# Rotary products from one projection, with DMAs between partitions for the rest

## Chip, cores and metric

One core of a Trainium2 chip. Time is device microseconds of one launch of the whole kernel; the change touches the attention stage, which is most of it.

## What is computed

A transformer layer in float32 over x of 16 sequences x 512 tokens x 256: attention (16 heads of 64, latents of 128, rotary embedding) and, beside it, a mixture of 8 experts to which each token is assigned by a balanced routing. Cut to the lines that matter here:

```python
c_q = h @ w_down_q.T;  c_kv = h @ w_down_kv.T
q = (c_q @ w_up_q.T).reshape(b, s, H, DH).transpose(0, 2, 1, 3)    # k, v alike from c_kv
e, o = (xr[..., 0::2], xr[..., 1::2])                              # for q and for k
rot = jnp.stack([e * cos - o * sin, e * sin + o * cos], axis=-1).reshape(xr.shape)
attn = jax.nn.softmax(einsum(q, k) * scale);  out = einsum(attn, v) @ w_out.T + residual
```

So neighbouring channels e and o are rotated against each other. [...]

## The kernel before

Three stages follow each other: layer norm (with the experts' scores), attention, experts. Attention handles the 16 sequences in a loop over pairs of sequences (even, odd), the last two written out. Within a sequence it takes the heads in 8 pairs; p is the pair in the sequence, g the pair over all. All engines run the same loop, each its own instruction stream, tied by semaphores. For pair p the body does four things at once: scores, exponentials and products with V of pair p; the row maxima of pair p + 1; the projections and rotations of pair p + 2; and one step of the experts' routing, which needs a sum over partitions in a part of the pairs (13 of the 16 of two sequences, none in the last two).

Precision: products need more than one pass of the fast float32 format, so a value is split in a rounded part and a rest. `qC` holds the rounded queries of a head in its own 64 partitions and again in the other 64, where they meet the rest of the keys; `kA` holds rounded keys and rest, `kB` the rounded keys once more, in partitions 0 to 63, for the rest of the queries in `qD`.

The path of a projection, with lines:

- PE, `project` (L471): three matmuls into the one PSUM buffer `xb` (L436 to L438). The weights are there twice, as they are and with neighbouring columns swapped; so there are four of these per pair: qA, qB (swapped), kA, kB.
- DVE, `rotate` (L872, instruction L878): xb times the cosine (A) or the signed sine (B) into `rot`. The buffer xb is shared with the denominators (`den_rows`) and the routing sum (`total` L544, `take_total`); its uses are numbered by `x_order`.
- GpSimd, `sum_q` and `sum_k` (L998, L1005): A + B into `qr`, `kr`. Its other work in a pair: `q_rest` (L991) and two sums of exponentials (`add_half`, L1012).
- ScalarE, `rounded` (L653): per head two casts of the queries (L661, L662: own half and other half) and one of the keys (L665), which signals `hi_ready`; `rounded_k` (L667): two casts into kB. Then come the four exponentials (L678).
- DVE, `k_rest` (L861) and `q_rest` (L866): the rests.
- PE and DVE, the maxima: PE writes two 128x512 tiles into the buffer `mb` (`maxima`, L496), DVE reduces them (`reduce`, L870), four times per pair, then PE transposes the result (L501) and DVE spreads it (`row_maxima`, L884).

The order in each queue is written out by hand. PE in one pair: scores 0, 1, maxima 0, qA, maxima 1, scores 2, qB, maxima 2, scores 3, kA, routing sum, maxima 3, kB, transposition; in the fifth and sixth pair the next sequence's transpositions and latents; three products with V (L524), denominators (L534), the fourth product. After the eighth pair come the output projection and the next sequence's V (ScalarE copies it out, L688). DVE in one pair: a routing step, k_rest twice, q_rest, den_rows, reduce 0, qA, reciprocals, reduce 1, normalise, qB, reduce 2, kA, take_total, reduce 3, kB, row_maxima, a routing step.

SP's queue does four things per sequence: it loads z of the next sequence, then the residual rows into the same tile, waits for out_done, and stores.

Of the kernel before, what the change touches and what calls it, by code (L numbers as in the profile page):

```python
# [7 lines left out]
F32 = mybir.dt.float32  # L8
# [10 lines left out]
H = 16  # L19
# [16 lines left out]
def layer_norm_stage(nc, t, a, B):  # L36
# [8 lines left out]
    with ExitStack() as c:  # L45
# [3 lines left out]
        for n in (*(f"{w}{k}" for w in ("x_loaded", "stored") for k in range(4)), "stats_ready", "aggr_ready", "rows_ready", "z_ready", "base_ready",  # L49
# [16 lines left out]
               (("wq", [P, 2, H * DH]), ("wk", [P, 2, H * DH]), ("wv", [P, H * DH]), ("wd", [P, KD, 2, L]))}  # L66
# [5 lines left out]
            (t["cos"][:], a["cos"]), (t["sin"][:], a["sin"]), (t["own"][:], a["own_tile"]),  # L72
# [179 lines left out]
def attention_stage(nc, t, a, B):  # L252
# [18 lines left out]
    with ExitStack() as c:  # L271
# [6 lines left out]
        wq, wk, wv, wd, wo, cos, sin, own, gb = [t[n] for n in ("wq", "wk", "wv", "wd", "wo", "cos", "sin", "own", "gb")]  # L278
# [5 lines left out]
        rot = sb("rot", [P, 4, S])  # L284
# [43 lines left out]
        hi_ready, kb_ready = sem("hi_ready"), sem("kb_ready")  # L328
# [29 lines left out]
        def x_order(kind):  # L358

            order = []  # L360
            for p in range(PAIRS):
                ahead = p + 2 < PAIRS or kind != "odd_last"
                order += [(w, p + 2) for w in ("qA", "qB", "kA")] if ahead else []
                order += [("total", p)] if kind in TOTALS and TOTALS[kind] + p < SUMS else []
                order += [("kB", p + 2)] if ahead else []
# [14 lines left out]
        def x_uses(i, odd, last):  # L380

            before = 8 + (X_EVEN + X_ODD) * i + ((X_EVEN_LAST if last else X_EVEN) if odd else 0)
            return before, ("odd" if odd else "even") + ("_last" if last else "")
# [15 lines left out]
        WHAT = {"qA": (wq, 0, 0), "qB": (wq, 1, 0), "kA": (wk, 0, 1), "kB": (wk, 1, 1)}  # L399
# [4 lines left out]
        def _(sp):  # L404
            def load_z(b):
                sp.dma_start(zr[:], t["rows_by_seq"][b][:, :, 0:D]).then_inc(z_loaded, 16)

            def body(i, odd, last_two):
                b, last = 2 * i + odd, last_two and odd == 1
                if not last:  # L410

                    sp.wait_ge(res_stored, 16 * b + STORED0)
                    sp.sem_inc(reload, 1)
                    load_z(b + 1)

                    sp.wait_ge(ring_full, ring_at(b, "z") + 1)
                else:
                    sp.wait_ge(res_stored, 16 * b + STORED0)
                sp.sem_inc(reload, 1)
                sp.dma_start(zr[:], t["rows_by_seq"][b][:, :, D:2 * D]).then_inc(res_loaded, 16)  # L420
# [5 lines left out]
            sp.sem_inc(res_stored, STORED0)  # L426
            each_pair(sp, body)
# [3 lines left out]
        def _(pe):  # L431
# [39 lines left out]
            def project(n, what, p, seq):  # L471
# [3 lines left out]
                if p % PAIRS == 0 and what == "qA":  # L475
                    pe.wait_ge(clo_ready, seq + 1)
                    pe.wait_ge(chi_ready, seq + 1)
                w, swap, which = WHAT[what]
                cols = slice((p % PAIRS) * P, (p % PAIRS + 1) * P)
                mm3(xb[:], [w[:, i, swap, cols] for i in range(2)], [cl[:, i, which] for i in range(2)],  # L480
                    True, True).then_inc(x_full, 1)

            def maxima(g, p, j, b=None):
# [19 lines left out]
            def scores(b, g, p, kt):  # L503
# [3 lines left out]
                if kt == 0:  # L507
                    pe.wait_ge(m_rows, g + 1)
                    pe.wait_ge(qlo_ready, 2 * g + 2)
                    pe.wait_ge(kb_ready, g + 1)  # L510
# [51 lines left out]
            def body(i, odd, last_two):  # L562
# [3 lines left out]
                for p in range(PAIRS):  # L566
# [25 lines left out]
                    proj("kB")  # L592
# [22 lines left out]
            for p in range(2):  # L615
                for j, what in enumerate(("qA", "qB", "kA", "kB")):
                    project(4 * p + j if p + j else None, what, p, 0)
# [6 lines left out]
        def _(act):  # L624
# [28 lines left out]
            def rounded(g, p, head, ring_done):  # L653

                par, s = p % 2, slice(head * DH, (head + 1) * DH)
                o = slice((1 - head) * DH, (2 - head) * DH)
# [5 lines left out]
                A.copy(qC[o, par, head], qr[s])  # L662
# [3 lines left out]

            def rounded_k(p):  # L667
                par = p % 2
                for head in range(2):
                    last = A.copy(kB[0:DH, par, head], kr[head * DH:(head + 1) * DH])  # L670
                last.then_inc(kb_ready, 1)
# [8 lines left out]
            def body(i, odd, last_two):  # L680
# [8 lines left out]
                for p in range(PAIRS):  # L689
# [3 lines left out]
                    if nxt:  # L693
                        rounded(g + 1, p + 1, 0, done)
                        rounded(g + 1, p + 1, 1, None)
                        rounded_k(p + 1)
# [6 lines left out]
                    if p == 5 and not last:  # L703
                        latent(b + 1, ring_at(b, "c"), x_at(xs, ("kB", PAIRS - 1)) + 1)
# [6 lines left out]
            rounded_k(0)  # L711
# [3 lines left out]
        def _(dve):  # L715
# [156 lines left out]
            def rotate(n, what, g):  # L872

                dve.wait_ge(x_full, n + 1)
                q = what[0] == "q"
# [603 lines left out]
```

## Time and profile before

| | |
|---|---|
| runs of the kernel | 3391.04 us median of 3 (3381.88 to 3404.98) |
| the profiled execution | 3401.81 us, span 3400.0 us, mean granted clock 0.954 |
| PE busy | 2886.4 us (85%), 12466 instructions |
| DVE busy | 2308.9 us (68%), 3526 |
| ScalarE busy | 1463.6 us (43%), 1959 |
| GpSimd busy | 1518.0 us (45%), 945 |
| DMA | 100.81 MB, mean 30 GB/s |

Shares are averages over the whole span. PE is TensorE's matmuls, DVE VectorE, ACT ScalarE, POOL GpSimd. Matmuls overlap, so their starts tell more than their durations. In brackets behind a row stands how long the engine was idle before it and what ended that. The clock is the share of TensorE's full speed that was granted: 1.00 is 2.4 GHz, 0.50 is 1.2 GHz.

### The profile page before, as it was taken

The page shows a single profiled execution, that of the slowest core. Times are in us where ns is not written, and L with a number is a line of the kernel's source. Part 1 is how long each engine was busy: PE and PEld are TensorE (multiplying, and loading weights), DVE is VectorE, ACT ScalarE, POOL GpSimd, SP SyncE. Part 2 cuts the span into 40 slices and gives each one's busy share as a digit, 9 for nine tenths or more (in the row PEclk, how much of TensorE's full clock was granted, in tenths as well). Part 3 has the DMA queues.
Part 4 walks back from the last instruction along what each step waited for, and adds up shares of the span by engine and source line. Part 5 has one row for each costly group of instructions (what it writes and reads, how often), then busy time and mean ns, then how long its engine had stood idle before and what let it go on. Part 6 is the DMA issues. An engine that isn't in the chain of part 4 may idle for free. (4 is left out here: it accounts for less than half of the span.)

```text
span 3400.0 us, 40779 instructions
## 1 busy us (share of the span) xinstructions
PE 2886.4 (85%) x12466; PEld 1801.7 (53%) x12466; DVE 2308.9 (68%) x3526; ACT 1463.6 (43%) x1959; POOL 1518.0 (45%) x945
## 2 busy tenths in 40 slices
PE   4578888888888888888888888888888998598887
PEld 1244545454545454545454545454545454477777
DVE  4468686868686858685868586868686757265665
ACT  3445454535454545454535354545444544122322
POOL 2135353435353535343535343535343757444543
PEclk8789999999999999999999999999999999799999
DMA  6300000000000000000000000000000000323231
GB/s 229 136 1 7 13 7 14 7 13 7 14 7 13 7 14 7 13 7 14 7 13 7 14 7 13 7 14 7 13 7 13 7 13 1 96 83 108 82 109 38
DMA packets 77829, 100.81 MB, mean 30 GB/s; under 512 B 16689, under 2 KB 60593, under 8 KB 77361
## 3 DMA queue, kind: packets, MB, share of 16 engines
q1 hardware_dynamic: 67248, 72.97, 6.6%
q0 software_dynamic: 10368, 25.21, 2.3%
q8 instruction: 109, 1.79, 0.2%
q14 instruction: 104, 0.84, 0.1%
HBM read 64.57 MB, written 33.59 MB: 29 GB/s over the span
## 5 line engine op out<-in xcount | busy, mean ns | idle before, releaser
L1012 POOL TENSOR_TENSOR at_halves<-at_probs 128x1024 f32<-128x1024 f32 x256 | 608.4, 2377 | 546.6 <-ACT at_probs L678 393.6
L678 ACT ACTIVATE at_probs<-at_ring 128x1024 f32<-128x1024 f32 x512 | 511.8, 1023 | 645.1 <-PE at_ring L514 645.1
L870 DVE TENSOR_REDUCE at_mx<-at_maxima 128x2 f32<-128x1024 f32 x512 | 618.8, 1209 | 110.8 <-PE at_maxima L496 110.6
L524 PE MATMUL at_out<-at_probs,at_V 128*64 128x512 f32 x2048 | 507.3, 618 | 0.0
L496 PE MATMUL at_maxima<-at_kA,at_qC 128*128 128x512 f32 x1024 | 374.7, 448 | 155.8 <-DVE at_mx L870 127.8
L513 PE MATMUL at_ring<-at_qC,at_kA 128*128 128x512 f32 x1024 | 430.3, 420 | 0.8 <-ACT at_V L688 0.3
L514 PE MATMUL at_ring<-at_qD,at_kB 72*128 72x512 f32 x1024 | 414.1, 404 | 0.0
L991 POOL TENSOR_TENSOR at_qD<-at_qr,at_qC 64x512 fp32r<-64x512 f32 x128 | 184.6, 1442 | 461.6 <-ACT at_kA L665 461.4
L861 DVE TENSOR_TENSOR at_kA<-at_kr,at_kA 64x512 fp32r<-64x512 f32 x256 | 193.1, 754 | 245.4 <-ACT at_kA L665 227.2
L496 PEld LDWEIGHTS at_maxima<-at_kA,at_qC 128*128 128x128 f32 x1024 | 171.4, 198 | 294.4 <-DVE at_mx L870 165.3
L998 POOL TENSOR_TENSOR at_qr<-at_rot 128x512 f32<-128x512 f32 x128 | 164.2, 1283 | 285.7 <-DVE at_rot L878 285.7
L513 PEld LDWEIGHTS at_ring<-at_qC,at_kA 128*128 128x128 f32 x1024 | 201.0, 196 | 146.2 <-issue 96.8
L524 PEld LDWEIGHTS at_out<-at_probs,at_V 128*64 128x64 f32 x2048 | 139.8, 141 | 250.6 <-issue 233.5
L665 ACT CAST at_kA<-at_kr 64x512 fp32r<-64x512 f32 x256 | 157.9, 617 | 264.8 <-POOL at_kr L1005 262.8
L1253 PE MATMUL ff_ps_o<-ff_w,ff_hh 128*128 128x256 f32 x1536 | 210.3, 288 | 39.8 <-DVE ff_hh L1331 39.8
L534 PE MATMUL at_mixed<-at_halves,ones 128*64 128x512 f32 x1024 | 241.6, 592 | 0.0
L688 ACT COPY at_V<-at_ring 128x1024 f32<-128x1024 f32 x64 | 64.9, 1014 | 388.7 <-PE at_ring L438 388.7
L1253 PEld LDWEIGHTS ff_ps_o<-ff_w,ff_hh 128*128 128x128 f32 x1536 | 201.8, 192 | 55.8 <-DVE ff_hh L1331 48.0
L557 PE MATMUL at_maxima<-at_wo,at_oT 128*128 128x256 f32 x1024 | 225.3, 381 | 0.0
L514 PEld LDWEIGHTS at_ring<-at_qD,at_kB 72*128 72x128 f32 x1024 | 200.3, 196 | 41.1
L878 DVE TENSOR_TENSOR at_rot<-at_mixed,at_cos 128x512 f32<-128x512 f32 x256 | 177.0, 691 | 55.7 <-PE at_mixed L438 50.1
L557 PEld LDWEIGHTS at_maxima<-at_wo,at_oT 128*128 128x128 f32 x1024 | 193.2, 190 | 38.6 <-issue 13.0
(165 smaller groups left out, 4836.2 us busy)
## 6 DMA issues: line engine op xcount, KB each, us to landing
rows_scratch<-ln_zb SPq DMA_DIRECT2D x16, 1024.0 KB, 8.6
at_zr<-rows_scratch SPq DMA_DIRECT2D x32, 512.0 KB, 3.4
ff_raw<-in_w SPq DMA_DIRECT2D x16, 1024.0 KB, 8.2
ln_x<-in_x SPq DMA_DIRECT2D x16, 512.0 KB, 3.4
rows_scratch<-at_zr SPq DMA_DIRECT2D x16, 512.0 KB, 3.1
raw_wq<-in_wq SPq DMA_DIRECT2D x1, 1024.0 KB
raw_wk<-in_wk SPq DMA_DIRECT2D x1, 1024.0 KB
at_wo<-in_woT SPq DMA_DIRECT2D x1, 1024.0 KB
```

The costliest lines, as they stand in the source:

```text
L496: last = T.matmul(mb[:, i], qC[:, par, head, q * P:(q + 1) * P], kA[:, par, head], start=True, stop=True)
L513: T.matmul(slot[:, head], kA[:, par, head, keys], qC[:, par, head], start=True, stop=False)
L514: last = T.matmul(slot[:, head], kB[0:DH + MROWS, par, head, keys], qD[0:DH + MROWS, par, head], start=False, stop=True)
L524: last = T.matmul(po[head * DH:(head + 1) * DH], V[:, kt, h * DH:(h + 1) * DH], probs[:, p % 2, kt, head], start=(kt == 0), stop=(kt == TQ ...
L534: last = T.matmul(xb[head * DH:(head + 1) * DH], t["ones"][:, 0:DH], halves[:, half, head], start=(half == 0), stop=(half == 1))
L557: last = T.matmul(mb[:, q // 2, (q % 2) * D:(q % 2 + 1) * D], oT[:, p, q * P:(q + 1) * P], wo[:, p], start=(p == 0 and q % 2 == 0), stop=( ...
L678: A.activation(probs[:, p % 2, kt], ring[ring_local(b, "S", p, kt) % 2][:], ACT.Exp, scale=SCALE).then_inc(ring_read, 1)
L861: V_.tensor_tensor(kA[o, par, head], kr[s], kA[s, par, head].bitcast(F32), ALU.subtract).then_inc(alo_ready, 1)
L870: V_.tensor_reduce(mx[:, 2 * j:2 * j + 2], mb[:], AX.X, ALU.max, negate=True).then_inc(m_read, 1)
L991: G.tensor_tensor(qD[0:DH, p % 2, 0], qr[0:DH], qC[0:DH, p % 2, 0].bitcast(F32), ALU.subtract).then_inc(qlo_ready, 1)
L1012: G.tensor_tensor(halves[:, half], probs[:, p % 2, 2 * half], probs[:, p % 2, 2 * half + 1], ALU.add).then_inc(halves_added, 1)
L1253: last = T.matmul(acc(q), xx, ww, start=(f == 0 and m == 0 and q % 2 == 0), stop=(f == NF - 1 and m == 2), skip_group_check=True)
```

## The change

1. The swapped copies of the weights are gone, and with them qB and kB: one projection for q, one for k. `project` runs twice per pair instead of four times, six matmuls instead of twelve.
2. `rotate` multiplies the one projection by cosine and sine in a single instruction of 128x1024, the PSUM buffer read twice. The sine's sign sits on the other partition of a pair than before.
3. Two DMAs per projection, on SP's queue, move the sine products from even to odd partitions and back into `crossed`; each is 64 rows of 2 KB. GpSimd waits for them and adds.
4. ScalarE no longer writes the second copy of the rounded queries (L662) nor kB (L670). Two DMAs per head on SP's queue copy them; PE waits for the first before a head's maxima and for the second before a pair's scores.
5. The order changes on PE and DVE: k is projected and multiplied before reduce 2 and no longer after it; no projection stands between maxima 2 and the transposition.
6. SP's queue now issues eight more DMAs per pair, each behind its waits; the loads of z and of the residual stand in the first and the sixth pair, behind that pair's DMAs.

```diff
-        WHAT = {"qA": (wq, 0, 0), "qB": (wq, 1, 0), "kA": (wk, 0, 1), "kB": (wk, 1, 1)}
+        WHAT = {"q": (wq, 0), "k": (wk, 1)}
...
+            def cross(n, what, g):
+                w, done, summed = (0, q_crossed, qr_ready) if what == "q" else (1, k_crossed, kr_ready)
+                sp.wait_ge(x_read, n + 1)
...
+                    sp.wait_ge(summed, g)
...
+                sp.dma_start(crossed[0::2, w], rot[1::2, w, 1]).then_inc(done, 16)
+                sp.dma_start(crossed[1::2, w], rot[0::2, w, 1]).then_inc(done, 16)
+
+            def stack(g, p, head):
...
+                    sp.wait_ge(q_stacked[head], 16 * g)
...
+                    sp.wait_ge(k_stacked[head], 16 * g)
...
+                sp.wait_ge(hi_ready, 2 * g + head + 1)
...
+                sp.dma_start(qC[o, par, head].bitcast(F32), qC[s, par, head].bitcast(F32)).then_inc(q_stacked[head], 16)
+                sp.dma_start(kB[0:DH, par, head].bitcast(F32), kA[s, par, head].bitcast(F32)).then_inc(k_stacked[head], 16)
...
+                for p in range(PAIRS):
+                    g = PAIRS * b + p
+                    if not last or p + 1 < PAIRS:
+                        for head in range(2):
+                            stack(g + 1, p + 1, head)
+                    if not last or p + 2 < PAIRS:
+                        for what in ("q", "k"):
+                            cross(x_at(xs, (what, p + 2)), what, g + 2)
...
                 if j % 2 == 0:
                     pe.wait_ge(alo_ready, 2 * g + head + 1)
+                    pe.wait_ge(q_stacked[head], 16 * (g + 1))
...
                     mxs(0)
-                    proj("qA")
+                    proj("q")
+                    scores(b, g, p, 2)
                     mxs(1)
-                    scores(b, g, p, 2)
-                    proj("qB")
+                    proj("k")
+                    scores(b, g, p, 3)
                     mxs(2)
-                    scores(b, g, p, 3)
-                    proj("kA")
                     if ("total", p) in X[xs[1]]:
                         total(xs, i, p)
                     mxs(3)
-                    proj("kB")
...
                 A.copy(qC[s, par, head], qr[s])
-                A.copy(qC[o, par, head], qr[s])
...
-                V_.tensor_tensor(rot[:, (0 if q else 2) + (what[1] == "B")], xb[:], (sin if what[1] == "B" else cos)[:],
+                V_.tensor_tensor(rot[:, 0 if what == "q" else 1], xb[:].unsqueeze(1).broadcast_to([P, 2, S]), turns[:],
                                  ALU.mult).then_inc(x_read, 1)
...
                     red(0)
-                    turn("qA")
+                    turn("q")
                     if p:
                         reciprocals(xs, g - 1, p - 1)
                     red(1)
+                    turn("k")
                     if p:
                         normalise(b, last, g - 1, p - 1)
-                    turn("qB")
                     red(2)
-                    turn("kA")
                     if ("total", p) in X[xs[1]]:
                         take_total(xs, p)
                     red(3)
-                    turn("kB")
...
+                pool.wait_ge(q_crossed, 32 * (g + 1))
...
+                G.tensor_tensor(qr[:], rot[:, 0, 0], crossed[:, 0], ALU.add).then_inc(qr_ready, 1)
```

## Rows read from the trace of the kernel before

**Rows 1.** Busy time by engine: the attention stage, one pair's first and second half
```profile
core 0: us, PE busy (x) PEld busy (x) DVE busy (x) ACT busy (x) POOL busy (x), PEclk, DMA share, GB/s
150.00:2900.00 2750.00, 2402.76 (x9709) 1402.81 (x9710) 1957.47 (x2981) 1271.83 (x1677) 1256.43 (x733) 0.97 0.03 10
1440.40:1448.50 8.10, 8.10 (x36) 3.69 (x37) 7.35 (x13) 5.09 (x8) 2.54 (x2) 1.00 0.01 2
1448.50:1458.10 9.60, 7.15 (x28) 4.59 (x27) 8.35 (x12) 3.87 (x5) 6.04 (x3) 1.00 0.00 0
```

**Rows 2.** Timeline of that pair (start, duration in us, engine, line)
```profile
1440.36 0.27 PE L501 MATMUL at_maxima<-ident,at_mx 128*8 128x128 f32 x1 [0.62 <-DVE at_mx L870]
...
1448.53 1.23 DVE L870 TENSOR_REDUCE at_mx<-at_maxima 128x2 f32<-128x1024 f32 x1 [0.27 <-PE at_maxima L496]
...
1449.78 0.69 DVE L878 TENSOR_TENSOR at_rot<-at_mixed,at_cos 128x512 f32<-128x512 f32 x1
...
1453.61 1.21 DVE L870 TENSOR_REDUCE at_mx<-at_maxima 128x2 f32<-128x1024 f32 x1
...
1454.12 0.40 PE L436 MATMUL at_mixed<-at_cl,at_wk 128*128 128x512 f32 x1
...
1454.35 0.39 PE L437 MATMUL at_mixed<-at_cl,at_wk 128*128 128x512 f32 x1
...
1455.84 0.38 PE L544 MATMUL at_mixed<-at_rt_cnt,ones 128*128 128x7 f32 x2 [0.86 <-DVE at_rot L878]
...
1456.08 0.72 PE L496 MATMUL at_maxima<-at_kA,at_qC 128*128 128x512 f32 x2
...
1456.83 1.23 DVE L870 TENSOR_REDUCE at_mx<-at_maxima 128x2 f32<-128x1024 f32 x1 [0.41 <-PE at_maxima L496]
...
1458.11 0.27 PE L501 MATMUL at_maxima<-ident,at_mx 128*8 128x128 f32 x1 [0.62 <-DVE at_mx L870]
```

**Rows 3.** Timeline of a pair without a routing sum, second half
```profile
2665.10 1.22 DVE L870 TENSOR_REDUCE at_mx<-at_maxima 128x2 f32<-128x1024 f32 x1 [1.64 <-PE at_maxima L496]
...
2673.49 0.27 PE L501 MATMUL at_maxima<-ident,at_mx 128*8 128x128 f32 x1 [0.27 <-DVE at_mx L870]
```

**Rows 4.** Timeline of PE: a pair of 19.43 us, its first and last transposition
```profile
1131.10 0.27 PE L501 MATMUL at_maxima<-ident,at_mx 128*8 128x128 f32 x1 [0.62 <-DVE at_mx L870]
...
1150.53 0.27 PE L501 MATMUL at_maxima<-ident,at_mx 128*8 128x128 f32 x1 [0.62 <-DVE at_mx L870]
```

**Rows 5.** Busy time and granted clock (PEclk) around transpositions and a sequence's start
```profile
2653.50:2656.90 3.40, 3.08 (x12) 1.60 (x10) 3.27 (x5) 2.26 (x3) 2.83 (x2) 1.00 0.00 0
1110.20:1113.60 3.40, 1.93 (x11) 1.19 (x10) 2.39 (x4) 1.61 (x3) 2.60 (x2) 1.00 0.01 2
1127.90:1131.30 3.40, 1.93 (x10) 1.15 (x9) 2.34 (x4) 1.66 (x3) 2.65 (x2) 1.00 0.01 2
1131.30:1134.70 3.40, 3.40 (x9) 1.00 (x10) 3.07 (x8) 1.65 (x3) 2.26 (x2) 0.50 0.00 0
1407.90:1411.30 3.40, 1.43 (x5) 0.86 (x5) 1.94 (x4) 3.31 (x7) 1.79 (x1) 0.98 0.00 0
1411.30:1418.10 6.80, 5.57 (x13) 4.42 (x14) 4.25 (x6) 2.83 (x3) 2.78 (x2) 0.51 0.00 0
```

**Rows 6.** Group of instructions: DVE over 1024 elements, PSUM and SBUF inputs
```profile
L954 DVE TENSOR_TENSOR at_zr<-at_zr,at_maxima 128x1024 f32<-128x1024 f32 x16 | 19.5, 1222 | 198.3 <-PE at_maxima L557 198.3
```

**Rows 7.** DMA issues: KB each, median us from issue to landing
```profile
at_zr<-rows_scratch SPq DMA_DIRECT2D x32, 512.0 KB, 3.4
...
ident<-in_ident SPq DMA_DIRECT2D x1, 64.0 KB, 1.9
```

**Rows 8.** Timeline of the first pair of a sequence
```profile
1405.20 1.01 ACT L688 COPY at_V<-at_ring 128x1024 f32<-128x1024 f32 x1 [0.36 <-PE at_ring L438]
...
1411.26 1.22 DVE L870 TENSOR_REDUCE at_mx<-at_maxima 128x2 f32<-128x1024 f32 x1
...
1422.61 0.27 PE L501 MATMUL at_maxima<-ident,at_mx 128*8 128x128 f32 x1 [0.62 <-DVE at_mx L870]
```

More of the change, by code:

```diff
@@ L327, in attention_stage @@
         qr_ready, kr_ready = sem("qr_ready"), sem("kr_ready")
-        hi_ready, kb_ready = sem("hi_ready"), sem("kb_ready")
+        hi_ready = sem("hi_ready")
+        q_crossed, k_crossed = sem("q_crossed"), sem("k_crossed")
+        q_stacked, k_stacked = [sem(f"q_stacked{h}") for h in range(2)], [sem(f"k_stacked{h}") for h in range(2)]
         alo_ready, qlo_ready = sem("alo_ready"), sem("qlo_ready")
@@ L380, in x_uses @@
         def x_uses(i, odd, last):
-            before = 8 + (X_EVEN + X_ODD) * i + ((X_EVEN_LAST if last else X_EVEN) if odd else 0)
+            before = 4 + (X_EVEN + X_ODD) * i + ((X_EVEN_LAST if last else X_EVEN) if odd else 0)
             return before, ("odd" if odd else "even") + ("_last" if last else "")
@@ L408, in body @@
             def body(i, odd, last_two):
                 b, last = 2 * i + odd, last_two and odd == 1
[L410 to L420, printed above, removed]
+                xs = x_uses(i, odd, last_two)
@@ L426, in _ @@
             sp.sem_inc(res_stored, STORED0)
+            for p in range(2):
+                for j, what in enumerate(("q", "k")):
+                    cross(2 * p + j, what, p)
+                if p == 0:
+                    for head in range(2):
+                        stack(0, 0, head)
             each_pair(sp, body)
@@ L474, in project @@
                     pe.wait_ge(x_read, n)
-                if p % PAIRS == 0 and what == "qA":
+                if p % PAIRS == 0 and what == "q":
                     pe.wait_ge(clo_ready, seq + 1)
                     pe.wait_ge(chi_ready, seq + 1)
-                w, swap, which = WHAT[what]
+                w, which = WHAT[what]
                 cols = slice((p % PAIRS) * P, (p % PAIRS + 1) * P)
-                mm3(xb[:], [w[:, i, swap, cols] for i in range(2)], [cl[:, i, which] for i in range(2)],
+                mm3(xb[:], [w[:, i, cols] for i in range(2)], [cl[:, i, which] for i in range(2)],
                     True, True).then_inc(x_full, 1)
@@ L509, in scores @@
                     pe.wait_ge(qlo_ready, 2 * g + 2)
-                    pe.wait_ge(kb_ready, g + 1)
+                    for head in range(2):
+                        pe.wait_ge(k_stacked[head], 16 * (g + 1))
                 keys = slice(kt * P, (kt + 1) * P)
@@ L615, in _ @@
             for p in range(2):
-                for j, what in enumerate(("qA", "qB", "kA", "kB")):
-                    project(4 * p + j if p + j else None, what, p, 0)
+                for j, what in enumerate(("q", "k")):
+                    project(2 * p + j if p + j else None, what, p, 0)
             for j in range(4):
@@ L1049, in _ @@
             for p in range(2):
-                sum_q(4 * p + 1, p)
-                sum_k(4 * p + 3, p)
+                sum_q(p)
+                sum_k(p)
                 if p == 0:
```

78 lines of the change are left out of this document (42 added, 36 removed).

## The prediction

> **What bounds the kernel now.** The page's shares come first, then the busy time of the attention stage alone, where nearly all of the change lies: of 2750 us PE is busy for 2403, DVE for 1957, and nothing else comes near [rows 1]. That average suggests that whatever takes matmuls away from PE pays. The stage repeats one body for 128 pairs of heads, so I next read one ordinary pair in the timeline. One pair lasts from one transposition of the maxima (L501) to the next: 1440.36 to 1458.11, 17.75 us. It has two halves with different limits.
>
> First half, 1440.4 to 1448.5: PE is busy without a gap (8.10 of 8.10 us, [rows 1]): twelve products with V, the denominators, four more products, the first two score tiles and maxima 0. DVE waits here for PE: reduce 0 at 1448.53 begins when maxima 0 arrive, and DVE had stood ready for 0.27 us [rows 2].
>
> Second half, 1448.5 to 1458.1: PE is busy for 7.15 of 9.60 us, DVE for 8.35 [rows 1]. PE and DVE hand the one maxima buffer to and fro: reduce 0, 1, 2, 3, each 1.2 us, and nothing of the next may start before the last is read. In between DVE does the cosine and sine products and the normalising. The reader is to see in [rows 2] that the cosine product follows reduce 0 at once and that reduce 2, six instructions later, starts at 1453.61 with no idle time noted before it: DVE is never kept waiting, and the idle time is PE's. So this half is a chain of DVE instructions, and projections are what PE does while it waits. Only between reduce 2 and reduce 3 does PE set the pace: the routing sum must wait until the cosine product of the keys has read the shared buffer (PE waits 0.86 us for it, until 1455.84), and maxima 3 stand behind the sum in PE's queue, so that reduce 3 starts at 1456.83 [rows 2]. Pairs without a routing sum lack that: there reduce 0 to transposition takes 2665.10 to 2673.49, 8.39 us instead of 9.58 [rows 3], and a pair 16.55.
>
> Third, the granted clock. The pair from 1131.10 to 1150.53 lasts 19.43 us instead of 17.75 [rows 4]. Its work is the same; in its first 3.4 us the clock was 0.50, the 1.2 GHz level, while the engine sums products with V, which it alone sets [rows 5]. In the 3.4 us before, at the end of the second half, PE had been busy for 1.93 us. At the same place a pair earlier it was also busy for 1.93 us and nothing fell [rows 5]. Taking all 128 transpositions, ten pairs have this extra 1.6 to 1.7 us, all of them in sequences that route. In pairs without a routing sum PE is busy for 3.08 of the 3.4 us before the transposition and none of them loses it. At each start of a sequence PE is busy for only 1.43 of 3.4 us, and then the clock is at 0.51 for 6.8 us [rows 5]. So: 3.08 busy, never; 1.93, now and then; 1.43, each time.
>
> **The change part by part.**
>
> *Projections.* Six of twelve matmuls of a pair go: 6 x 0.23 us (the distance between two starts in [rows 2], 1454.12 and 1454.35) = 1.4 us of PE, 180 us over 128 pairs. All of them lie in the second half, where PE waits for DVE. On the path they are worth nothing.
>
> *Products with cosine and sine.* Four of 128x512 become two of 128x1024. The trace has 0.69 us for 512 elements, and 1.22 us for 1024 in an addition that reads PSUM and SBUF in the same way [rows 2, 6]. Back to back, 0.61 becomes 1.14. All in all nothing is won (4 x 0.61 = 2.44, 2 x 1.14 = 2.28), but they move. Before, three stood between reduce 0 and reduce 3, and the fourth hid behind the transposition; now both long ones stand ahead of reduce 2. From reduce 0 to reduce 2: 5.08 us before (1448.53 to 1453.61), plus 2 x 0.53 = 6.14. From reduce 2 to reduce 3 the sum and its wait for the buffer are gone, since the keys were read earlier: reduce 1.21, plus maxima 3 of 0.72 and 0.1 for two handovers = 2.03, instead of 3.22. Reduce 3 to transposition stays 1.28. Together 9.45 us. Against 9.58 in pairs with a sum that is 0.13 less; against 8.39 in pairs without, 1.06 more. There are 77 of the one kind and 33 of the other after a sequence's first pair: -10 and +35 us.
>
> *ScalarE.* Four casts of 0.62 us go from each pair. ScalarE waits for PE in the exponentials and for GpSimd before the keys' cast, so that hides, but hi_ready of head 1 comes 0.62 us sooner. What that is worth is in the first half, where PE sets the time: nothing.
>
> *The DMAs.* Eight of 128 KB per pair on SP's queue. The trace has 64 KB in 1.9 us and 512 KB in 3.4 us [rows 7]; 128 KB must lie between, and I take 2.5 us, 3.4 at most. Crossing: the keys are read 5.6 us after reduce 0 starts and are crossed by 8.1 to 9.0; GpSimd comes to sum_k only after sum_q and its second half-sum, about 8.9 by my estimate (sum_q ends at 6.5, the half-sum takes 2.4), so this costs 0 to 0.1, and kr is ready at 10.2 us after reduce 0, 0.75 after the transposition. The casts give hi_ready at 10.8, and the stacked queries are there by 13.3 to 14.2. Behind that wait stand maxima 0 of the next pair and all of PE's queue; PE gets there at 9.45 + 7.5 = 16.9. So each hop has 2.7 us to spare; a pair is later by what a hop takes beyond some 6 us. On SP the crossings of the next pair, the loads of z and of the residual, and the store stand behind these waits; those loads are needed tens of microseconds later. At a sequence's end the wait for out_done stands ahead of the next stack, but that is over before ScalarE has left the copies of V, which it must do first anyway.
>
> *First pair of a sequence.* Here ScalarE comes from the copies of V, and PE waits for the keys. The last copy ends at 1406.2 [rows 8], two casts later head 0 is out, and the stacking hop puts maxima 0 at about 1410.0, 1.1 us later than now, but head 1 comes 0.62 sooner and reduce 0 starts at 1410.7 instead of 1411.26. Then PE no longer has twelve projections to do at half clock: 11.35 us to the transposition, from 1411.26 [rows 8], become 1.25 + 1.14 + 1.2 + 1.14 + 1.21 + 0.82 + 1.28 = 8.0 at full clock, some 10 at half. I take -2 us (bounds -4 and +1) x 16 = -32 us.
>
> *Before attention.* Weights of 2048 columns shrink to 1024: two subtractions lose the time of 1024 columns, some 1.1 us by [rows 6], and two casts, which I put at half of that. Four of the prologue's eight projections go, and a hop comes. I estimate -8 us, between -12 and 0.
>
> *The clock.* In the changed second half PE has done maxima 2 and the sum by the time reduce 2 begins. From there to the transposition, 1.21 + 0.82 + 1.28 = 3.3 us, it has only maxima 3, 0.7 us. That is 0.7 to 1.2 busy in the last 3.4 us, less than 1.93 (falls now and then) and less than 1.43 (falls each time). So I expect a fall at about every transposition, in all 126 pairs that have a next one. What follows the transposition is the half that PE alone sets, so it pays: 1.68 us for 3.4 us at the lower level [rows 4, 5]. A fall that begins sooner also stretches maxima 3 and the transposition; one that begins so early that half of it lies in DVE's chain costs 1.0; two in a row, as in the 6.8 us row, up to 2.6. I take 1.8: 126 x 1.8 = +227 us, less the ten falls there are now, 10 x 1.65 = -17.
>
> The Trainium skill says the same in "TensorE: Matmul & The Clock Gate", HAM oscillation: a loop in which TensorE waits in every round is throttled again in every round and starts each burst cold. The trace agrees at the start of every sequence. The same page, under Why this matters for your kernels, asks only that TensorE has no long idle gaps between bursts; read so, with gaps of 2 us at most here, nothing more would fall, and the time would be that of rival 1. The trace speaks against that reading: in pairs like that of 1131.10 the longest gap is 0.86 us [rows 2], and yet ten of them fell.
>
> **The sum.** Against the profiled execution, 3402 us (span 3400): +227 - 17 + 35 - 10 - 32 - 8 = +195, 3597. The median of the runs shown is 11 us under that execution, so 3586.
>
> **The rivals.**
> 1. The clock falls no oftener than now. For it: at 1.93 busy it mostly held. Against: 0.7 to 1.2 busy is below every stretch that held. Then 35 - 10 - 32 - 8 = -15: 3376. Chance 0.11.
> 2. PE sets the whole pair, so the matmuls are time. For it: 85% busy, and no gap in the first half. Against: DVE's unbroken row of instructions in the second. It decides if DVE's long products cost no more than the short ones. 3391 - 180 = 3210: faster. Chance 0.04.
> 3. The hops are late: each microsecond beyond some 6 adds 126 us. With hops of 8 us each pair loses 2 more: 3586 + 250 = 3840. For it: eight transfers per pair on one queue, with six waits between. Against: 64 KB in 1.9 us. Chance 0.05.
>
> **How the numbers follow.** Forecast 0.80. Its own range is 1.0 to 2.6 us per fall: 3485 to 3687. For 8 in 10 I reach a little past both ends, for falls that come in most pairs only and for the bounds of the first pair: 3460 to 3700. A measurement of this kernel can tell about 1% from no change. Slower by over 1%: forecast, rival 3 and nothing else, 0.85. Within 1%: most of rival 1, 0.08. Faster: rival 2 and the rest of rival 1, 0.07.
>
> **What would show it.** The granted clock near 0.88 in attention, instead of 0.97 [rows 1], with 0.5 after most transpositions; pairs of about 19.3 us whether they have a sum or not; 9.4 us from reduce 0 to transposition; maxima 0 waiting for no DMA except at a sequence's start. The forecast is wrong if the second half is shorter than 8.4 us, or if the clock holds with PE idle for 2.5 of 3.4 us.

## The result and the profile after

The changed kernel takes 3675.19 us (median of 4 runs, 3674.39 to 3677.68) against 3398.01 for the kernel before on the same chip (4 runs). The ratio of the means is 1.0823, 95% interval 1.0777 to 1.0869. It is slower, as forecast, but by 277 us where the sum said 188 to 195. The span of the profiled execution is 3672.5 us, 272.5 more than before.

From the page of the profile after, busy time of each engine and the granted clock over 40 slices of the span:

```profile
PE 2972.1 (81%) x11698; PEld 1755.7 (48%) x11698; DVE 2297.6 (63%) x3270; ACT 1136.5 (31%) x1447; POOL 1508.8 (41%) x945
...
PEclk8688888888888888888888888888888888899999
```

Fewer matmuls, a span 272 us longer, and a clock of 0.8 in nearly every slice of attention. Busy time and clock by stretch, after (us, then busy and count per engine, PEclk, DMA share, GB/s), which answer to [rows 1] and [rows 5]:

```profile
core 0: us, PE busy (x) PEld busy (x) DVE busy (x) ACT busy (x) POOL busy (x), PEclk, DMA share, GB/s
623.90:634.40 10.50, 10.48 (x36) 4.45 (x37) 6.17 (x12) 3.14 (x5) 1.86 (x2) 0.77 0.23 52
634.40:643.90 9.50, 5.83 (x23) 3.47 (x22) 8.59 (x10) 3.24 (x4) 6.29 (x4) 0.92 0.15 56
640.40:643.80 3.40, 0.90 (x4) 0.37 (x3) 2.64 (x4) 0.62 (x1) 3.40 (x3) 0.80 0.21 77
621.80:628.60 6.80, 5.48 (x15) 1.51 (x17) 4.70 (x9) 1.75 (x3) 3.96 (x3) 0.51 0.30 76
...
150.00:3170.00 3020.00, 2489.81 (x8934) 1357.21 (x8936) 1942.98 (x2722) 944.71 (x1165) 1243.46 (x732) 0.85 0.19 53
```

The clock over attention is 0.85, where it was 0.97 [rows 1]. Around the transposition at 623.92 the engine runs at 0.51 for 6.8 us. Before, a fall in an ordinary pair was 3.4 us long and lay behind the transposition [rows 5]; 6.8 us was seen only at a sequence's start.

Timeline of that pair, after (start, duration in us, engine, line, with the idle time ahead and its releaser):

```profile
622.64 1.22 DVE L901 TENSOR_REDUCE at_mx<-at_maxima 128x2 f32<-128x1024 f32 x1 [0.99 <-PE at_maxima L538]
...
623.92 0.38 PE L543 MATMUL at_maxima<-ident,at_mx 128*8 128x128 f32 x1 [1.32 <-DVE at_mx L901]
...
624.23 5.04 PE L567 MATMUL at_out<-at_probs,at_V 128*64 128x512 f32 x12
...
628.62 1.41 DVE L892 TENSOR_TENSOR at_kA<-at_kr,at_kA 64x512 fp32r<-64x512 f32 x2 [0.61 <-DVE at_rt_cnt L796]
...
634.42 1.23 DVE L901 TENSOR_REDUCE at_mx<-at_maxima 128x2 f32<-128x1024 f32 x1 [2.67 <-PE at_maxima L538]
...
635.68 1.22 DVE L908 TENSOR_TENSOR at_rot<-at_mixed,at_turns 128x1024 f32<-128x1024 f32 x1
...
638.84 1.21 DVE L908 TENSOR_TENSOR at_rot<-at_mixed,at_turns 128x1024 f32<-128x1024 f32 x1
...
640.57 1.21 DVE L901 TENSOR_REDUCE at_mx<-at_maxima 128x2 f32<-128x1024 f32 x1
...
641.83 0.74 PE L538 MATMUL at_maxima<-at_kA,at_qC 128*128 128x512 f32 x2 [1.27 <-DVE at_mx L901]
...
642.61 1.22 DVE L901 TENSOR_REDUCE at_mx<-at_maxima 128x2 f32<-128x1024 f32 x1 [0.76 <-PE at_maxima L538]
...
643.88 0.38 PE L543 MATMUL at_maxima<-ident,at_mx 128*8 128x128 f32 x1 [1.32 <-DVE at_mx L901]
```

The second half, reduce 0 at 634.42 to the transposition at 643.88, is 9.46 us long: the forecast was 9.45. From reduce 2 on (640.57) PE has only maxima 3, and it idles for 1.27 us before and 1.32 us behind them. The first half, 623.92 to 634.42, is 10.50 us instead of 8.17, and DVE waits 2.67 us for PE, where it waited 0.27 [rows 2]. The twelve products with V take 5.04 us. That is where the time went: 2.33 us, half of the 4.7 us of the fall that lie behind the transposition (623.92 to 628.6).

This pair is typical. By the clock record of the trace, 107 of 126 transpositions have such a fall of 6.8 us. It begins 1.0 to 2.9 us ahead of the transposition, so that 3.9 to 5.9 us of it, 5.1 in the mean, lie behind. Nearly all the others are transpositions at or near a sequence's start or in the last two sequences, with shorter falls.

Ordinary pairs last 19.9 to 20.4 us, with a routing sum and without, where they were 17.75 and 16.55. The crossing moves the sine products between neighbouring partitions, on which neighbouring channels lie; the stacking copies move a head between the lower and the upper 64 partitions. Their DMAs in the page of the profile after (KB each, median us to landing), and the waits between 190 and 3150 us (total, times, longest):

```profile
at_crossed<-at_rot SPq DMA_DIRECT2D x512, 128.0 KB
at_qC<-at_qC SPq DMA_DIRECT2D x256, 128.0 KB, 2.2
at_kB<-at_kA SPq DMA_DIRECT2D x256, 128.0 KB, 2.3
```

```profile
POOL at_qr L1026 <- DMA at_crossed<-at_rot: 381.1, 126, 10.5
...
PE at_maxima L538 <- DMA at_qC<-at_qC: 32.0, 15, 3.7
...
POOL at_kr L1032 <- DMA at_crossed<-at_rot: 4.3, 8, 1.0
```

Maxima 0 wait for the stacking hop 15 times, once at nearly every sequence's start and hardly elsewhere. GpSimd waits for the queries' crossing in every pair, some 3 us each time, and for the keys' almost never.

### The profile page after: what moved, and what is told of

The parts are those of the page before. It is cut to its first block and busy times, and to the rows that moved or that the text cites. A ratio compares the mean times of both kernels' runs of the same rounds, so it can differ in the third digit from the quotient of the medians.

```text
span 3672.5 us, 41124 instructions
## 1 busy us (share of the span) xinstructions
PE 2972.1 (81%) x11698; PEld 1755.7 (48%) x11698; DVE 2297.6 (63%) x3270; ACT 1136.5 (31%) x1447; POOL 1508.8 (41%) x945
## 5 line engine op out<-in xcount | busy, mean ns | idle before, releaser
L567 PE MATMUL at_out<-at_probs,at_V 128*64 128x512 f32 x2048 | 721.3, 846 | 0.0
L892 DVE TENSOR_TENSOR at_kA<-at_kr,at_kA 64x512 fp32r<-64x512 f32 x256 | 240.8, 941 | 218.5 <-ACT at_kA L704 197.2
L567 PEld LDWEIGHTS at_out<-at_probs,at_V 128*64 128x64 f32 x2048 | 183.4, 188 | 386.2 <-issue 375.7
L538 PEld LDWEIGHTS at_maxima<-at_kA,at_qC 128*128 128x128 f32 x1024 | 182.2, 202 | 366.6 <-DVE at_mx L901 216.2
L908 DVE TENSOR_TENSOR at_rot<-at_mixed,at_turns 128x1024 f32<-128x1024 f32 x256 | 311.4, 1216 | 29.7 <-PE at_mixed L479 25.0
L1026 POOL TENSOR_TENSOR at_qr<-at_rot,at_crossed 128x512 f32<-128x512 f32 x128 | 162.1, 1266 | 392.2 <-DMA at_crossed<-at_rot 392.2
```

Of the source, the lines that this page charges most:

```text
L538: last = T.matmul(mb[:, i], qC[:, par, head, q * P:(q + 1) * P], kA[:, par, head], start=True, stop=True)
L567: last = T.matmul(po[head * DH:(head + 1) * DH], V[:, kt, h * DH:(h + 1) * DH], probs[:, p % 2, kt, head], start=(kt == 0), stop=(kt == TQ ...
L892: V_.tensor_tensor(kA[o, par, head], kr[s], kA[s, par, head].bitcast(F32), ALU.subtract).then_inc(alo_ready, 1)
L908: V_.tensor_tensor(rot[:, 0 if what == "q" else 1], xb[:].unsqueeze(1).broadcast_to([P, 2, S]), turns[:], ALU.mult).then_inc(x_read, 1)
```

## The experiments

The theory: the change makes DVE's chain hardly longer, but leaves TensorE so little to do at the end of each pair that the clock falls there each time, and the half that follows pays. The rivals: the DMA hops are late; the new order of projections and products costs the time. The ratios are of means, each to runs of the kernel before taken together with that kernel (medians 3390 to 3406 us), so they differ a little from what the medians in the table give. The last column adds up the stretches at 0.5 of the clock that begin between 190 and 2890 us of each trace; for e9, whose attention ends at 2839, it isn't given.

| kernel | median us | ratio to before [95%] | us at half clock |
|---|---|---|---|
| before | 3398.01 | 1 | 147 |
| after | 3675.19 | 1.0823 [1.0777, 1.0869] | 792 |
| e1_fill10 | 3414.62 | 1.0047 [1.0023, 1.0071] | 75 |
| e6_fill4 | 3488.87 | 1.0278 [1.0238, 1.0319] | 334 |
| e2_before_less | 3412.50 | 1.0044 [1.0018, 1.0071] | 256 |
| e3_casts_back | 3684.26 | 1.0842 [1.0794, 1.0891] | 785 |
| e7_hop2 | 3793.31 | 1.1176 [1.1133, 1.1219] | 802 |
| e5_order_back | 3815.22 | 1.1237 [1.1191, 1.1283] | 874 |
| e4_pv_early | 3481.50 | 1.0241 [1.0194, 1.0288] | 328 |
| e9_fill_late | 3434.49 (one run) | | |
| e10_before_pv | 3391.97 | 0.9968 [0.9953, 0.9984] | 137 |
| e8_best | 3323.91 | 0.9804 [0.9761, 0.9847] | 157 |

**More work for TensorE (e1, e6).** Matmuls whose result nobody reads are put where PE idles, five ahead of the sum and maxima 3, five behind them.

```diff
+            def idle(n, count):
+                if count:
+                    pe.wait_ge(x_read, n + 1)
+                for _ in range(count):
+                    T.matmul(xb[:], wk[:, 0, 0:P], cl[:, 0, 1], start=True, stop=True)
...
                     mxs(2)
+                    if ahead:
+                        idle(x_at(xs, ("k", p + 2)), 5)
+                    has = ("total", p) in X[xs[1]]
...
                     mxs(3)
+                    if ahead:
+                        idle(x_at(xs, ("total", p) if has else ("k", p + 2)), 5)
```

> The changed kernel with ten more matmuls per pair of heads, whose result nobody reads: five into the shared PSUM buffer after maxima 2, once the keys are read from it, and five after maxima 3. Nothing is taken away. Clock theory (the loss is the granted clock falling at each transposition because PE idles through DVE's chain): the falls within pairs vanish, a pair goes from 20.2 us to 9.45 + 8.2 = 17.7, and the kernel from 3675 to about 3390 us although it does more. Theory of late hops or contention of the DMAs: nothing of them changes, so 3675 or slower.

PE in the timeline of e1, one second half's end:

```profile
929.33 0.70 PE L538 MATMUL at_maxima<-at_kA,at_qC 128*128 128x512 f32 x2 [0.31 <-DVE at_mx L912]
930.27 1.43 PE L585 MATMUL at_mixed<-at_cl,at_wk 128*128 128x512 f32 x5 [0.25 <-DVE at_rot L919]
...
932.00 0.73 PE L538 MATMUL at_maxima<-at_kA,at_qC 128*128 128x512 f32 x2 [0.18 <-DVE at_mx L912]
932.57 1.33 PE L585 MATMUL at_mixed<-at_cl,at_wk 128*128 128x512 f32 x5
934.05 0.27 PE L543 MATMUL at_maxima<-ident,at_mx 128*8 128x128 f32 x1 [0.15 <-DVE at_mx L912]
934.25 2.80 PE L567 MATMUL at_out<-at_probs,at_V 128*64 128x512 f32 x12
```

Windows of e1 (the 3.4 us ahead of a transposition; the stage):

```profile
877.30:880.70 3.40, 3.25 (x15) 2.34 (x14) 2.61 (x3) 1.26 (x2) 2.73 (x2) 1.00 0.39 109
150.00:2900.00 2750.00, 2481.61 (x10154) 1487.15 (x10156) 1947.16 (x2718) 940.46 (x1161) 1238.59 (x729) 0.98 0.22 59
```

1260 added matmuls make the changed kernel 261 us faster. Pairs last 916.44 to 934.05 = 17.61 us, which is 9.45 + 8.17, and the clock over the stage is 0.98. The twelve products with V take 2.80 us where they took 5.04. Since the transfers, the products and the order are all those of the change, they are not what costs. From the first transposition to that of the fifteenth sequence's start, 112 pairs, it is 2388.4 us before, 2608.6 after and 2339.1 in e1: 269.5 / 112 = 2.4 us of clock per pair, and 49 us less than before without the clock.

With two and two in place of five and five:

> As the run with ten idle matmuls per pair, but with four: two after maxima 2 and two behind maxima 3, fewer than the six that the change takes away. Clock theory: in the last 3.4 us before the transposition PE is then busy for some 1.5 us instead of 1.0, and the stretch with little work is cut in two; falls in part of the pairs only: 3430 to 3560 us. If each pair needs all the work it had before, still 3675.

3488.87 lies in the range given. The clock falls in part of the pairs, which last 17.6 to 19.8 us, and the half-clock time is between the two.

**Less work for TensorE in the kernel before (e2).** Nothing of the change but fewer matmuls. Of the three products of each projection this kernel leaves out one or two, so its q and k are less exact.

```diff
-                mm3(xb[:], [w[:, i, swap, cols] for i in range(2)], [cl[:, i, which] for i in range(2)],
-                    True, True).then_inc(x_full, 1)
+                wt, x = [w[:, i, swap, cols] for i in range(2)], [cl[:, i, which] for i in range(2)]
+                if swap:
+                    T.matmul(xb[:], wt[0], x[0], start=True, stop=True).then_inc(x_full, 1)
+                else:
+                    T.matmul(xb[:], wt[0], x[0], start=True, stop=False)
+                    T.matmul(xb[:], wt[0], x[1], start=False, stop=True).then_inc(x_full, 1)
```

> The kernel before with six of its twelve projection matmuls per pair left out (each swapped projection keeps one of three, each plain one two of three); the rest, no DMA between partitions, casts, order and DVE's products as they are. Clock theory: PE has 1.4 us less per pair, all of it in DVE's chain; the chain stays at 9.6 us with a routing sum and 8.4 without, and the clock now falls at nearly each transposition, 1.7 to 2.6 us per pair: 3391 + 126 x 2.1 = about 3650 us, slower with less work. Theory that the DMAs make the loss: no slower than 3391 us. Theory that matmuls are time: 3210 us.

A miss: 3412.50, 15 us more than the median before and not some 250. Windows of e2, the 3.4 us ahead of two transpositions and behind each:

```profile
421.70:425.10 3.40, 1.48 (x7) 0.71 (x5) 2.44 (x5) 2.12 (x3) 3.10 (x2) 1.00 0.02 5
425.20:428.60 3.40, 3.40 (x11) 1.07 (x13) 3.20 (x8) 1.51 (x3) 2.12 (x2) 0.61 0.00 0
440.90:444.30 3.40, 1.49 (x7) 0.71 (x5) 2.44 (x5) 2.13 (x3) 3.09 (x2) 1.00 0.01 2
444.40:447.80 3.40, 3.40 (x17) 1.22 (x19) 3.07 (x8) 1.50 (x3) 2.12 (x2) 1.00 0.00 0
```

With practically the same work ahead, one fell and the other did not; 1.48 busy is "now and then", not "each time" as the prediction's ladder had it from sequence starts. Six matmuls less per pair don't make the loss by themselves: half-clock time grows by 109 us, and the kernel by 15. They gain little either. A pair with a routing sum and without a fall lasts 17.52 us instead of 17.74, one without a sum 16.55 as before. What differs from the changed kernel is what is left at the pair's end. In e2 one matmul of a projection still stands behind maxima 3, and PE is busy for 1.5 of 3.4 us; after, none does, and it is busy for 0.90. So it seems to matter which matmuls go, and not only how many. No run gives the changed kernel just that one matmul back; e6, with two of them behind maxima 3 and two ahead, comes nearest.

**The transfers and the casts (e3, e7).** In e3 the stacking DMAs are undone and the casts are back on ScalarE, with the projections, long products and crossing of the change:

```diff
-                        for head in range(2):
-                            stack(g + 1, p + 1, head)
...
                 A.copy(qC[s, par, head], qr[s])
+                A.copy(qC[slice((1 - head) * DH, (2 - head) * DH), par, head], qr[s])
...
+                    last = A.copy(kB[0:DH, par, head], kr[head * DH:(head + 1) * DH])
```

> The changed kernel with the stacking DMAs undone: ScalarE makes the second copy of the queries and kB again, the crossing DMAs and everything else stay. If the stacking hops and the casts are both hidden, 3675 us within 1%, with a microsecond per sequence either way at its first pair. If the stacking hops hold up the maxima in each pair, faster by more than 40 us; if ScalarE's casts were on the path, slower.

3684.26, 0.2% from the changed kernel: stacking by DMA costs nothing in ordinary pairs, and brings some 1.5 us at a sequence's start (43.8 us long in e3, 42.3 in the changed kernel). ScalarE is busy for 1465.0 us there instead of 1136.5, and all of that is off the path.

In e7 each hop of the queries goes twice, one after the other:

```diff
                 sp.wait_ge(hi_ready, 2 * g + head + 1)
+                sp.dma_start(crossed[o, 2], qC[s, par, head].bitcast(F32)).then_inc(q_first[head], 16)
+                sp.wait_ge(q_first[head], 16 * (g + 1))
```

> The changed kernel with the hop of the stacked queries doubled: each copy of a head is made to a spare tile first, awaited, and then made in place, some 2.2 us later. If the hops have the room that the prediction gives them (2.7 us at least in an ordinary pair), the time stays at 3675, apart from the first pair of a sequence, 16 x 2.2 = 35 us at most. If they are on the path of each pair: 126 x 2.2 = +280 us.

3793.31, 118 us more and not the 35 at most. Ordinary pairs are unchanged, 20.2 to 20.4 us: the 2.7 us to spare are there. A sequence's start is 45.0 us long instead of 42.3, 38 us over the first fourteen. The other 83 lie in the last two sequences, 442.3 us instead of 358.9, with pairs of up to 32.5. So late hops do cost, but at only two places: the sequences' starts and the last two sequences.

**The order (e5).** The keys' projection goes back behind maxima 2 and its product behind reduce 2.

```diff
-                    mxs(1)
-                    proj("k")
-                    scores(b, g, p, 3)
                     mxs(2)
+                    scores(b, g, p, 3)
+                    proj("k")
...
                     red(1)
-                    turn("k")
...
                     red(2)
+                    turn("k")
```

> The changed kernel with the order before: the keys' projection after maxima 2 and score tile 3, their product after reduce 2. Same instructions. By the second half laid out as in the prediction: reduce 0 to transposition 9.9 us with a routing sum (the sum waits for the keys' product again) and 8.7 without. Theory that falls come from too long a stretch with little PE work: it runs from the keys' projection to the transposition, some 3.9 us with a sum, 2.7 without, so falls stay in pairs with a sum (some 20.5 us each) and thin out in those without (17 to 19): within 2% of 3675. If the order alone made the loss: back near 3400.

A miss: 3815.22, 140 us more. Its timeline:

```profile
1216.91 1.22 DVE L901 TENSOR_REDUCE at_mx<-at_maxima 128x2 f32<-128x1024 f32 x1 [2.67 <-PE at_maxima L538]
...
1224.08 0.63 PE L477 MATMUL at_mixed<-at_cl,at_wk 128*128 128x512 f32 x1
...
1224.51 0.63 PE L478 MATMUL at_mixed<-at_cl,at_wk 128*128 128x512 f32 x1
...
1225.56 1.23 DVE L908 TENSOR_TENSOR at_rot<-at_mixed,at_turns 128x1024 f32<-128x1024 f32 x1 [1.72 <-PE at_mixed L479]
...
1229.18 0.38 PE L543 MATMUL at_maxima<-ident,at_mx 128*8 128x128 f32 x1 [1.32 <-DVE at_mx L901]
```

This second half lasts 12.27 us, where 9.9 was expected. DVE now waits 1.72 us for the projection, and most of that is the clock again: the score tile and the projection ahead of the product, seven matmuls, start 0.43 us apart instead of 0.23, which makes 7 x 0.20 = 1.4 us. So a fall inside DVE's chain is not free when DVE comes to wait for the matmuls in it. Behind the product the sum and maxima 3 wait again, as before the change. GpSimd also waits for the keys' crossing, 191.6 us in all where it was 4.3. The early order isn't the loss. How much of the 140 us is the old order and how much the falls that it moves forward, this run doesn't separate.

**Useful work in the gap (e4).** Instead of idle matmuls, products with V that are due anyway:

```diff
                         total(xs, i, p)
+                    times_v(b, g, p, 0)
+                    times_v(b, g, p, 1)
                     mxs(3)
+                    times_v(b, g, p, 2)
...
-                    for kt in range(TQ - 1):
-                        times_v(b, g, p, kt)
```

> The changed kernel with three of a pair's four products with V moved into DVE's chain: tiles 0 and 1 before maxima 3, tile 2 behind them. Same instructions. Clock theory: PE is busy before the transposition, no falls in pairs; and PE's half after it shrinks by 3 x 0.86 = 2.6 us to 5.6, where DVE's own work of 6.7 to 7.9 us then ends last: a pair takes 9.45 + 6.7 to 7.9 = 16.2 to 17.3 us, the kernel 3190 to 3340. If falls don't depend on PE's work ahead of the transposition: 3675 - 128 x 0.3, some 3640 us.

3481.50, where 3190 to 3340 was expected: a miss in the whole, though not in ordinary pairs. Three ordinary pairs of each sequence last 16.6 to 17.7 us, as expected. But the second of every other sequence lasts 22, and the fifth and sixth 23 and 25. Rows of e4: a second pair (DVE's subtractions ahead of the maxima, GpSimd beside them, PE's next projection), then a fifth pair:

```profile
1257.82 3.45 DVE L893 TENSOR_TENSOR at_kA<-at_kr,at_kA 64x512 fp32r<-64x512 f32 x2 [0.24 <-DVE at_rt_cnt L797]
...
1258.25 2.47 POOL L1040 TENSOR_TENSOR at_halves<-at_probs 128x1024 f32<-128x1024 f32 x1 [3.34 <-ACT at_probs L712]
...
1262.55 0.79 PE L477 MATMUL at_mixed<-at_cl,at_wq 128*128 128x512 f32 x1 [3.19 <-DVE at_rec L924]
...
1332.45 2.57 POOL L1040 TENSOR_TENSOR at_halves<-at_probs 128x1024 f32<-128x1024 f32 x1 [0.18 <-ACT at_probs L712]
1332.74 2.82 DVE L898 TENSOR_TENSOR at_qD<-at_qr,at_qC 64x512 fp32r<-64x512 f32 x1
...
1336.25 0.79 PE L477 MATMUL at_mixed<-at_cl,at_wq 128*128 128x512 f32 x1 [4.01 <-DVE at_rec L924]
```

The same two subtractions take 1.41 us in the changed kernel (628.62 above), where GpSimd isn't adding halves beside them. A shorter first half has moved one beside the other. The Trainium skill, "SBUF — State Buffer", Who interferes with whom, says that a VectorE instruction with both inputs in SBUF contends with a GpSimd instruction that reads SBUF, and that the one that comes second is blocked until the other ends; the rows agree (DVE ends at 1261.27, 0.55 us behind GpSimd's 1260.72). That is 2 us, and the pair is some 5 longer than others. The rest goes with what follows: PE idles for 1.60 and 3.19 us in wait of DVE, and from 1261.26 to 1268.09 the clock is at 0.50, in the middle of the pair. The fifth pair has the same. Its last subtraction takes 2.82 us beside GpSimd, where it takes 0.68 us in the changed kernel's pair above, PE idles for 4.01 us, and the clock is at 0.50 from 1332.94 to 1339.76. Nearly all of the 328 us at half clock in e4 lie in second, fifth and sixth pairs and in the last two sequences.

**The last two sequences (e9).** Here the kernel also writes the token order by 64 small indirect DMAs of GpSimd. In e9, e1's kernel writes them behind attention instead.

```diff
-                        scatter_order(range(NT * (k - 1) // (2 * PAIRS - 1), NT * k // (2 * PAIRS - 1)) if k else ())
...
             each_pair(pool, body)
+            scatter_order(range(NT))
```

> The run with ten idle matmuls per pair, with one thing moved: the 64 indirect DMAs from GpSimd that write the token order, spread over the pairs of the last two sequences, are all issued after attention. Theory that they hold up the hops between partitions: the last two sequences have no pair over 20 us but those with transpositions or latents, and come from 369 us (first to last transposition) back to about 295; the crossing and stacking hops there land in 2.2 us as elsewhere instead of 4.9. The whole gets no faster, since the 64 writes now stand alone at the end. If something else in the last two sequences is late (no routing sums, no next sequence to prepare), they stay at about 369.

DMA issues of e1, 2500 to 2830 us:

```profile
at_qC<-at_qC SPq DMA_DIRECT2D x26, 128.0 KB, 4.1
at_kB<-at_kA SPq DMA_DIRECT2D x26, 128.0 KB, 4.3
...
order_scratch<-token_ids,at_rt_ge POOLq DMA_INDIRECT x42
```

and of e9, the same stretch:

```profile
at_crossed<-at_rot SPq DMA_DIRECT2D x64, 128.0 KB, 2.0
at_qC<-at_qC SPq DMA_DIRECT2D x32, 128.0 KB, 2.2
at_kB<-at_kA SPq DMA_DIRECT2D x32, 128.0 KB, 2.3
```

Waits of GpSimd for the crossing in the last two sequences, e1 and then e9 (total, times, longest):

```profile
POOL at_qr L1037 <- DMA at_crossed<-at_rot: 104.1, 15, 12.6
```

```profile
POOL at_qr L1037 <- DMA at_crossed<-at_rot: 39.4, 15, 3.6
```

From the first to the last transposition of these sequences: 301.1 us before, 358.9 after, 368.6 in e1, 311.2 in e9. With the indirect DMAs gone the hops land in half the time and the pairs are 17.6 us again; 295 was expected for the whole. In e9 GpSimd is also spared the issuing of these DMAs. But the kernel before issues the same 64 writes in the same place, has no hops to hold up, and keeps pairs of 16.5 us there. Moving them gains nothing in the end: 64 writes alone, 1.26 us apart, cost some 80 us behind attention, and e9 takes 3434.49.

**A kernel that beats both (e8), and its control (e10).** In six of eight pairs tile 0's products with V stand ahead of maxima 3, tile 1's behind, and two idle matmuls fill what is left; the fifth and sixth keep five and five idle ones.

```diff
+                    full = p in (4, 5)
+                    if ahead:
+                        idle(x_at(xs, ("k", p + 2)), 5 if full else 2)
                     if has:
                         total(xs, i, p)
+                    if not full:
+                        times_v(b, g, p, 0)
                     mxs(3)
+                    if not full:
+                        times_v(b, g, p, 1)
+                    elif ahead:
+                        idle(x_at(xs, ("total", p) if has else ("k", p + 2)), 5)
```

> The changed kernel with PE's idle time filled by work it has to do anyway: in six of eight pairs two idle matmuls and the products of tile 0 with V before maxima 3, those of tile 1 behind them; in the fifth and sixth pair ten idle matmuls. Clock theory: no falls in pairs, and the half after the transposition is up to 1.7 us shorter, until DVE's 6.7 to 7.9 us end last: 16.5 to 17.3 us per such pair instead of 17.6 with idle matmuls alone. 3415 us less some 80 x 0.7 = about 3350 us, a per cent faster than the kernel before.

Timeline of e8, three transpositions of ordinary pairs:

```profile
700.20 0.27 PE L543 MATMUL at_maxima<-ident,at_mx 128*8 128x128 f32 x1 [0.31 <-DVE at_mx L917]
...
716.68 0.27 PE L543 MATMUL at_maxima<-ident,at_mx 128*8 128x128 f32 x1 [0.31 <-DVE at_mx L917]
...
733.28 0.27 PE L543 MATMUL at_maxima<-ident,at_mx 128*8 128x128 f32 x1 [0.31 <-DVE at_mx L917]
```

3323.91 us, 0.9804 of the kernel before and its whole interval below 1: pairs of 16.5 and 16.6 us where they were 17.75. The control puts tile 0's products ahead of maxima 3 in the kernel before:

> The kernel before with one of the four products with V moved from PE's half of a pair into DVE's chain, ahead of the routing sum and maxima 3; same instructions. It asks whether the gain of the best version needs the change at all. DVE comes to reduce 0 only 0.27 us before PE in pairs with a routing step, so PE's half can shrink by 0.3 of the 0.86 us moved: 3391 - 77 x 0.3 - 33 x 0.8 = about 3340 us, if the product fits into PE's idle time before maxima 3; if it holds maxima 3 up, 3391 or slower.

That brings 0.3% (3391.97 us), not the 50 us or so expected: pairs of 17.45 with a sum, 16.67 without. In the kernel before DVE's own chain ends last in the second half, and the routing sum waits in it for the keys' product. The change takes that wait away, which makes it likely that the gain of e8 needs the change. It isn't shown: e10 moves one product with V per pair, where e8 moves two, and no kernel before with two of them moved was run.

## Why the prediction was right and where it missed

- **Second half.** 9.46 us for 9.45, and pairs of the same length with a sum and without. Six matmuls less were worth nothing on the path in pairs without a sum, and 0.2 us in those with one (e2). Right but for that.
- **Direction and cause.** The clock falls at about every transposition, and e1 gives back 261 of 277 us without touching anything else. Right.
- **The price of a fall.** This is the step that failed: "I take 1.8", from falls of 3.4 us that lie wholly behind the transposition. The falls are 6.8 us long in 107 of 126 pairs, as in the sequence-start row of [rows 5] that the text named as near the upper end. Some 5 us of each lie in the half that PE sets, and half of that is what a pair pays: 2.4 us measured (269.5 / 112). Over 126 pairs that would be 76 us more than the sum had. That it nearly equals the whole error of 78 is partly luck, since two smaller errors almost cancel (the balance, below).
- **The ladder of busy time.** "1.43, each time" came from sequence starts only. In ordinary pairs of e2 PE is busy for 1.48 ahead of a transposition, and the clock falls in some of them only. For 0.90 the answer was right, but the time of e2 forecast by the same reasoning was wrong by over 200 us.
- **The hops.** 2.2 us for 2.5; maxima 0 wait at sequence starts only; a doubled hop is hidden in ordinary pairs (e7). Missed: the last two sequences, where hops and indirect DMAs meet (shown in e1 and e9, not in the changed kernel itself). After, four pairs there last 22.8 to 26.5 us, and the stretch is 57.8 us longer than before, of which 14 falls at 2.4 explain 34. Rival 3 is true at this one place.
- **First pairs, stage start.** Without falls the first fourteen sequences are 49 us shorter than before (e1), where the forecast's terms beside the new falls give 33 for them (17 for the falls of before that go, 10 and 28 less, 22 more): a start is 3 us shorter at full clock rather than 2. The first transposition comes 6.6 us sooner (193.08 to 186.53) for 8.
- **The balance.** The span grew by 272.5: -6.6 ahead of the first transposition, +220.2 in the first fourteen sequences, +57.8 in the last two, +1.0 behind attention. Split in the same way, the forecast of +195 is -8, +169, +34 and 0. In the first fourteen sequences it missed 68 us of clock (112 x 0.6) and had 16 too much in the rest; in the last two it missed 24.
- **Rival 1** is out: the clock falls more often. The Trainium skill, "TensorE: Matmul & The Clock Gate", Why this matters for your kernels, advises against long idle gaps between bursts. Here none in the pair was longer than 1.4 us, and the clock fell. The same page's HAM oscillation has the clock fall in every round of a loop, as these rows do, but there TensorE waits some 3 to 5 us for a DMA in each round. So the prediction's "says the same" leaned on it too far: the round-by-round fall agrees, the long wait ahead of it does not. The measurement decides.

## What to carry to other kernels

Before taking matmuls from an engine that waits, look at what remains in the stretch ahead of its longest unbroken run of work: where so little remained here (0.90 of 3.4 us), the clock fell each round, and the run that followed paid half of whatever part of the fall reached into it. Take the price from the longest fall in the trace, not the usual one, if the new stretch is emptier than any that the trace has. Fill such a stretch with work that is due anyway, but read what a shorter half then collides with.

## What the runs showed of the hardware that wasn't expected

- The clock falls in every ordinary pair, though no idle gap in it is above 1.4 us (PE is busy for 0.90 of the last 3.4 us), and adding ten matmuls of 0.23 us per pair removes nearly all falls (792 us at half clock to 75). With equal work ahead (1.48 and 1.49 of 3.4 us) one transposition of e2 is followed by a fall and the next is not.
- Small indirect DMAs of GpSimd hold up plain DMAs on SP's queue: 128 KB within SBUF land in 4.1 to 4.3 us instead of 2.2, and a crossing was waited for up to 12.6 us.
- Two VectorE subtractions with both inputs in SBUF took 3.45 us instead of 1.41 beside an addition of GpSimd, and TensorE, which idled for them, then ran at half clock for 6.8 us.
